# Last layer of a two-layer kernel: a place of its own for each quarter of the attention projection, and another order at both ends

## What was changed

`attention` no longer waits for its last stores and starts the loads of the first four weight blocks of `layer_end`, whose ring now lies outside of both phases. In `layer_end` the turning of the reciprocals comes behind the first hidden products; the old rows of quarter 0 are loaded last; the output bias is added by GpSimd after the first round of units rather than ahead of it; the first product of unit 1 stands ahead of unit 0's choosing. The two halves of quarter q of the attention output get a place of their own, in normed rows whose last use is over (quarter 3 in the place of the gate and up weights), and the reciprocals pass through the ring of the weights. The projection weights are split after unit 12's hidden products, quarter 0 is prepared between the chunks of unit 15, and its output stands between those of units 14 and 15. The core of the diff:

```diff
             body(0, True, False)
             with sp.Fori(1, QUADS - 1) as it:
                 body(it, False, False)
+            load_next(sp)
             body(QUADS - 1, False, True)
-            for i in range(OS):
-                sp.wait_ge(o_stored[i], 16 * (G * HEADS * B // OS))
 
         @block.tensor
...
         inv_t = sb("inv_t", [P, 2, P])
-        size = 4 * NC * W
-        o_raw = [nc.alloc_sbuf_tensor_at(f"o_raw{i}", [P, QUADS, 2, W], F32, offset=x_at + 2 * i * size) for i in range(2)]
-        inv_b = [nc.alloc_sbuf_tensor_at(f"inv_b{i}", [P, QUADS, W], F32, offset=x_at + (4 + i) * size) for i in range(2)]
-        wo_hi = nc.alloc_sbuf_tensor_at("wo_hi", [P, QUADS, D], F32R, offset=x_at + 6 * size)
-        wo_lo = nc.alloc_sbuf_tensor_at("wo_lo", [P, QUADS, D], F32R, offset=x_at + 7 * size)
-        o_hi = [nc.alloc_sbuf_tensor_at(f"o_hi{i}", [P, QUADS, W], F32R, offset=gu_at + i * size) for i in range(2)]
-        o_lo = [nc.alloc_sbuf_tensor_at(f"o_lo{i}", [P, QUADS, W], F32R, offset=gu_at + (2 + i) * size) for i in range(2)]
+        size = 4 * KD * W
+        place = [(x_at + q * size, x_at + (TT + q) * size) for q in range(TT)]
+        wo_hi, wo_lo = (nc.alloc_sbuf_tensor_at(n, [P, QUADS, D], F32R, offset=place[0][i]) for i, n in enumerate(("wo_hi", "wo_lo")))
+        place = place[1:] + [(gu_at, gu_at + size)]
+        o_sum, o_half = ([nc.alloc_sbuf_tensor_at(f"{n}{q}", [P, QUADS, W], F32, offset=place[q][i]) for q in range(TT)]
+                         for i, n in enumerate(("o_sum", "o_half")))
+        o_lo, o_hi = ([nc.alloc_sbuf_tensor_at(f"{n}{q}", [P, QUADS, W], F32R, offset=place[q][i]) for q in range(TT)]
+                      for i, n in enumerate(("o_lo", "o_hi")))
         p_gate = ps("e_p_gate", [P, 2, W])
         p_up = ps("e_p_up", [P, 2, W])
...
-        def bank(u, j):
-
-            if u < UNITS - 1 or (u - UNITS) % 2 == 0:
+        LAST = [("unit", u) for u in range(UNITS - 1)] + [("rows", 0), ("unit", UNITS - 1)] + [("rows", q) for q in range(1, TT)]
+        turn_of = {step: n for n, step in enumerate(LAST)}
+
+        def bank(n, j):
+
+            if n < UNITS - 1 or (n - UNITS) % 2 == 0:
                 return p_out[:, j]
             return (p_gate if j < 2 else p_up)[:, j % 2]
+
+        def free_after(q):
+
+            return NC * min(UNITS, TT * (NG - 1) + q + 2)
...
+            def load_inv(n):
+                q, quad = divmod(n, QUADS)
+                if n < RING:
+                    sp.wait_ge(raw_split, wo_item(n) + 1)
+                else:
+                    sp.wait_ge(divided, n - RING + 1)
+                for h in range(4):
+                    to = raw[E * h:E * h + E, n % RING].rearrange("p (i n) -> p i n", i=J)
+                    sp.dma_start(to, spread[TT * quad + q, h:h + 1].to_broadcast([E, J, P])).then_inc(inv_in[n % RING], 16)
+
             def load_o(q):
-                if q >= 2:
-                    sp.wait_ge(o_split, QUADS * (q - 1))
-                for half in range(2):
-                    sp.dma_start(o_raw[q % 2][:, :, half], o_dram[:, half, :, q * W:(q + 1) * W].rearrange("q p t -> p q t"))\
-                        .then_inc(o_in[q % 2], 16)
-                for quad in range(QUADS):
-                    for h in range(4):
-                        to = inv_b[q % 2][E * h:E * h + E, quad].rearrange("p (i n) -> p i n", i=J)
-                        sp.dma_start(to, spread[TT * quad + q, h:h + 1].to_broadcast([E, J, P])).then_inc(inv_in[q % 2], 16)
-
-            for k in range(RING):
-                load_raw(k)
+                sp.wait_ge(up_done, free_after(q))
+                for half, to in enumerate((o_sum[q], o_half[q])):
+                    sp.dma_start(to[:], o_dram[:, half, :, q * W:(q + 1) * W].rearrange("q p t -> p q t")).then_inc(o_in[q], 16)
+
+            def store(q):
+                for j in range(0, J, 2):
+                    a = slice(J * q + j, J * q + j + 2)
+                    sp.wait_ge(added, J * turn_of["rows", q] + j + 2)
+                    sp.dma_start(rows[:, a], res[:, a]).then_inc(stored[q], 16)
+
             sp.dma_start(bias[:], t["v_bias"]).then_inc(const_in, 16)
             sp.dma_start(b_row[:], t["bo"].to_broadcast([P, D])).then_inc(const_in, 16)
-            load_raw(RING)
+            for k in range(RING, 12):
+                load_raw(k)
+                if k in (6, 8, 10):
+                    load_res(k // 2 - 2)
             sp.wait_ge(inv_copied, 1)
             sp.dma_start(inv_dram.rearrange("(k p) n -> p k n", p=P), inv_t[:]).then_inc(inv_out, 16)
-            for k in range(RING + 1, 12):
-                load_raw(k)
-                if k % 2 == 0:
-                    load_res(k // 2 - 3)
-            load_res(3)
+            for semaphore in o_stored:
+                sp.wait_ge(semaphore, 16 * (2 * HEADS * B // len(o_stored)))
+            load_res(0)
             for k in range(12, 12 * NG + QUADS):
                 load_raw(k)
             sp.wait_ge(inv_out, 16)
-            sp.wait_ge(up_done, NC * UNITS)
-            for q in range(2):
+            for n in range(RING):
+                load_inv(n)
+            for q in range(TT):
                 load_o(q)
-            for q in range(TT):
-                if q >= 1 and q + 1 < TT:
-                    load_o(q + 1)
-                for j in range(0, J, 2):
-                    a = slice(J * q + j, J * q + j + 2)
-                    sp.wait_ge(added, J * (UNITS + q) + j + 2)
-                    sp.dma_start(rows[:, a], res[:, a]).then_inc(stored[q], 16)
+                if q == TT - 2:
+                    for n in range(RING, 2 * RING):
+                        load_inv(n)
+            for q in range(2, TT):
+                for n in range(RING * q, RING * q + RING):
+                    load_inv(n)
+                store(q - 2)
+            for q in range(2, TT):
+                store(q)
             for q in range(TT):
...
+            def add_bias(q):
+                if q == 0:
+                    pool.wait_ge(const_in, 32)
+                pool.wait_ge(added, J * (q + 1))
+                for j in range(J):
+                    i = J * q + j
+                    pool.tensor_tensor(res[:, i], res[:, i], b_row[:], ALU.add).then_inc(res_biased, 1)
...
                 if g == 0:
-                    pool.wait_ge(const_in, 32)
-                    for i in range(NT):
-                        pool.wait_ge(res_in[i // J], 16)
-                        pool.tensor_tensor(res[:, i], res[:, i], b_row[:], ALU.add).then_inc(res_biased, 1)
-            pool.wait_ge(up_done, NC * UNITS)
+                    add_bias(0)
+                    add_bias(1)
+                if g == 1:
+                    add_bias(2)
+                    add_bias(3)
+            pool.wait_ge(up_done, NC * (UNITS - TT + 1))
             for q in range(QUADS):
                 split(wo_item(q), wo_hi[:, q], wo_lo[:, q])
             for q in range(TT):
-                pool.wait_ge(o_in[q % 2], 32 * (q // 2 + 1))
-                o = o_raw[q % 2]
+                pool.wait_ge(o_in[q], 32)
                 for quad in range(QUADS):
-                    pool.tensor_tensor(o[:, quad, 0], o[:, quad, 0], o[:, quad, 1], ALU.add).then_inc(summed, 1)
+                    pool.tensor_tensor(o_sum[q][:, quad], o_sum[q][:, quad], o_half[q][:, quad], ALU.add).then_inc(summed, 1)
...
                     if j == 0:
                         pe.wait_ge(raw_split, wo_item(QUADS - 1) + 1)
-                        pe.wait_ge(o_split, QUADS * (q + 1))
-                    pe.wait_ge(added, J * (u - 2) + j + 1)
+                        pe.wait_ge(o_split, QUADS * (u + 1))
+                if n == UNITS - 1:
+                    pe.wait_ge(hid_done, NC * UNITS)
+                elif n:
+                    pe.wait_ge(added, J * (n - (1 if n < UNITS - 1 else 2)) + j + 1)
...
-            pe.wait_ge(inverted, 1)
-            for i in range(2):
-                mm = pe.transpose(p_out[:, 0, i * P:(i + 1) * P], total[:, i * P:(i + 1) * P], ident[:, :])
-            mm.then_inc(inv_turned, 1)
             for u in range(UNITS):
                 for c in range(NC):
                     hidden(u, c)
+                if u == 0:
+                    pe.wait_ge(inverted, 1)
+                    for i in range(2):
+                        mm = pe.transpose(p_out[:, 0, i * P:(i + 1) * P], total[:, i * P:(i + 1) * P], ident[:, :])
+                    mm.then_inc(inv_turned, 1)
                 if u == 1:
                     pe.wait_ge(inv_copied, 1)
                 if u:
                     for j in range(J):
                         output(u - 1, j)
-            for u in range(UNITS - 1, UNITS + TT):
+            for n in range(UNITS - 1, len(LAST)):
                 for j in range(J):
-                    output(u, j)
+                    output(n, j)
...
+                if u == 0:
+                    silu(1, 0)
+                    act.wait_ge(inv_turned, 1)
```

(45 more changed lines are left out.)

## The computation

```python
xn = _layernorm(x)
x = x + _L1_attn_ref(xn, ...) + _L1_ffn_ref(xn, ...)

def _L1_attn_ref(x, W_qkv, b_qkv, W_out, b_out):   # 16 heads of 32, causal
    ...
    attn = softmax(scores)
    out = einsum('bhqk,bkhe->bqhe', attn, v).reshape(b, l, d)
    return out @ W_out.T + b_out

def _L1_ffn_ref(x, w_gate, w_up, w_down):          # 512 -> 2048 -> 512
    h = silu(x @ w_gate) * (x @ w_up)
    return keep_2_largest_of_4(h) @ w_down
```

## The kernel as it stood

| | before |
|---|---|
| median of 3 runs | 1838.36 us |
| profiled execution, its own time | 1838.27 us |
| its span | 1836.5 us |
| TensorE matmuls busy | 1714.6 us, 93% |
| VectorE busy | 1049.9 us, 57% |
| ScalarE busy | 736.7 us, 40% |
| GpSimd busy | 252.6 us, 14% |

### One profiled run, no edit

The page is one execution under the profiler, slowest core; times in us unless marked ns, Lnnn a source line. Parts: engine busy times, 40 slices in busy tenths (PEclk is TensorE's granted clock), DMA queues, the critical chain, the costliest instruction groups (busy, mean ns, idle before and its releaser), DMA issues. The chain is left out here.

```text
span 1836.5 us, 24383 instructions
## 1 busy us (share of the span) xinstructions
PE 1714.6 (93%) x8366; PEld 1378.2 (75%) x8366; DVE 1049.9 (57%) x1795; ACT 736.7 (40%) x1528; POOL 252.6 (14%) x247
## 2 busy tenths in 40 slices
PE   6999999999999899979998999976999999999875
PEld 3767877878878778857776777765888888888664
DVE  3322546455324542579997999837464564654653
ACT  4412222222113422279998999912222222222210
POOL 3001202101100030100000000072211310310321
PEclk9999999999999999989999999988999999999987
DMA  7200211010100159624444444150000100100444
GB/s 280 87 12 0 69 35 50 25 41 29 29 29 24 46 195 292 247 77 114 120 123 124 134 135 131 34 196 0 24 24 24 41 18 12 47 24 1 115 114 138
DMA packets 75669, 149.61 MB, mean 81 GB/s; under 512 B 9497, under 2 KB 26521, under 8 KB 74018
## 3 DMA queue, kind: packets, MB, share of 16 engines
q1 hardware_dynamic: 75554, 148.17, 26.1%
HBM read 101.87 MB, written 46.27 MB: 81 GB/s over the span
## 5 line engine op out<-in xcount | busy, mean ns | idle before, releaser
L1512 DVE TENSOR_TENSOR pt_lo<-p_turn,pt_hi 128x512 fp32r<-128x512 f32 (+3 forms) x384 | 200.9, 549 | 25.1 <-ACT pt_hi L1487 18.2
L1505 DVE TENSOR_REDUCE row_top<-p_score 128x1 f32<-128x128 f32 (+7 forms) x256 | 189.3, 749 | 21.0 <-PE p_score L1439 20.7
L1479 ACT ACTIVATE prob<-p_score,row_top 128x128 f32<-128x128 f32 (+7 forms) x256 | 189.6, 744 | 8.0 <-DVE row_top L1505 5.9
L1487 ACT ACTIVATE pt_hi<-p_turn 128x512 fp32r<-128x512 f32 (+3 forms) x384 | 181.8, 492 | 12.5 <-issue 4.8
L1450 PE MATMUL p_turn<-ident,prob 128*128 128x128 f32 x1152 | 183.3, 278 | 3.4 <-DVE pt_lo L1512 3.1
L958 DVE TENSOR_TENSOR hid<-hid,p_up 128x512 f32<-128x512 f32 x64 | 44.0, 687 | 222.8 <-PE p_up L435 207.1
L1812 DVE TENSOR_TENSOR e_hid<-e_hid,e_p_up 128x512 f32<-128x512 f32 x64 | 44.0, 687 | 214.8 <-PE e_p_up L1702 213.6
L1465 PE MATMUL p_o<-pt_hi,v 128*128 128x512 f32 (+3 forms) x384 | 149.2, 396 | 4.0 <-ACT o_both L1495 3.2
L1450 PEld LDWEIGHTS p_turn<-ident,prob 128*128 128x128 f32 x1152 | 133.3, 142 | 17.2 <-DVE pt_lo L1512 4.0
L1437 PE MATMUL p_score<-stack 128*128 128x512 f32 (+3 forms) x384 | 129.5, 392 | 14.3 <-PEq L53 7.0
L705 ACT ACTIVATE hid<-p_gate 128x512 f32<-128x512 f32 x64 | 38.3, 598 | 222.2 <-PE p_gate L435 222.1
(11 more groups left out here) (271 smaller groups left out, 4021.2 us busy)
## 6 DMA issues: line engine op xcount, KB each, us to landing
stack<-qk_parked SPq DMA_DIRECT2D x256, 128.0 KB, 3.8
qk_parked<-qk SPq DMA_DIRECT2D x16, 1024.0 KB, 3.9
raw<-in_wgu SPq DMA_DIRECT2D x32, 256.0 KB, 2.9
v_parked<-v_out SPq DMA_DIRECT2D x16, 512.0 KB, 5.5
v<-v_parked SPq DMA_DIRECT2D x8, 1024.0 KB, 9.5
o_parked<-o_both SPq DMA_DIRECT2D x64, 128.0 KB
e_raw<-in_wgu SPq DMA_DIRECT2D x32, 256.0 KB, 2.7
o_raw<-o_parked SPq DMA_DIRECT2D x8, 1024.0 KB
```

The lines of the kernel that those rows point to most:

```text
L1479: act.activation(prob[r // QB][:, h % 2, r % QB, 0:width_of(r)], p_score[:, r % 2, 0:width_of(r)], ACT.Exp, bias=top[:, r:r + 1], accum_ou ...
L1487: act.activation(pt_hi[:, (BL * h + j) % PT, c0:W], p_turn[:, (BL * h + j) % TB, c0:W], ACT.Copy).then_inc(rounded, 1)
L1505: dve.tensor_reduce(top[:, r:r + 1], p_score[:, r % 2, 0:width_of(r)], AX_X, ALU.max, negate=True).then_inc(topped, 1)
L1512: dve.tensor_tensor(pt_lo[:, slot, c0:W], p_turn[:, (BL * h + j) % TB, c0:W], pt_hi[:, slot, c0:W].bitcast(F32), ALU.subtract).then_inc(sp ...
```

## Forecast, written ahead of the run

The prediction took the last layer as bound by TensorE, losing time only at its two ends: 23.4 us at the start (5.8 + 14.9 + 2.7) plus 39.8 at the end, 63.2 of 1838.4, gives 1775 us, range 1767 to 1788.

## On the chip

The edit saved 3.5% of the run time.

The changed kernel took 1774.6 us (median of 4 runs, 1772.19 to 1775.7) against 1837.86 us (median of 4) for the kernel before: ratio 0.965, 95% interval 0.9633 to 0.9667, so 63.3 us less. The profiled execution is the fastest of the four: 1772.19 us, span 1770.0.

The account below looks back on a forecast made before the run.

Parts of the forecast that it names:

- own places let each load go without waiting for an output: Kernel's end: each later quarter's own place frees its load, with over 20 us to its turn; part of 39.8 us.
- the 14.9 us wait goes, because the product stands ahead and because the bias adds are spread: Last layer's start: unit 1's first product no longer waits behind unit 0's choosing, slowed by GpSimd's bias adds; 14.9 us gained.
- low clock: Last layer's start: with the second gap gone, one loss from TensorE's clock 0.50 after idling goes too; 2.7 us gained.
- the entry, 5.8 us: Last layer's start: no store wait, products ahead of the reciprocal, four blocks in place; about 5 us stay, 5.8 gained.
- a gap of about 1 us before unit 15's output: Kernel's end: VectorE's about 3 us more ahead of unit 15's choosing may leave a 0 to 2 us gap; 1 taken.
- The feared way, broadcasts through the ring of four that come late inside unit 15,: Kernel's end: VectorE stands at late broadcasts, the 40.8 us stay, some 30 us added; about 1845 us, chance of slower 0.02.

## Review

### Why the prediction came out right in its sum, and where its steps were off

The prediction took the kernel as bound by TensorE, with idle time at two places only, and summed what the change frees: 23.4 us at the start and 39.8 us at the end, 1775 us in all. Measured: 1774.6 us against 1837.9. The traces split the last layer at three marks of VectorE: the entry runs from attention's last subtractions to the first product of hidden values, the middle from there to the last such product, the end from there to the last addition. Entry and middle, the prediction's start, gave 6.8 + 16.4 = 23.2 us and the end 40.9 us.

**Main cause of the outcome.** TensorE's idle time in the last layer went, and with it the low clock after each gap. The largest part, 28.8 us, are two waits for late quarters of the attention output, 12.0 and 12.4 us, with the low clock behind each. The quarters were late because their loads stood in SyncE's queue behind stores that waited for additions. With the loads put ahead of the stores alone, in the kernel before and with its two sets of buffers, the end shrank from 106.1 to 77.3 us and the kernel from 1837.6 to 1808.5 us. Next, 14.9 us come from GpSimd's 16 bias adds no longer running beside VectorE's choosing: spread alone in the kernel before, they shortened the middle from 511.7 to 496.9 us and the kernel from 1838.9 to 1823.4. The moved product adds 1.5 us. The rest of the end, about 12 us (77.3 - 65.2), goes with quarter 0 being prepared and put out early. Its output between those of the last two units, which covers unit 15's choosing, put back alone, cost 9.7 us in the changed kernel; the other 2.4 us were not tested alone. The last 6.8 us are the entry.

**Step: own places let each load go without waiting for an output.** This is the step that failed as a reason, though its size was right. It saw that the later quarters have 20 us to spare, but named the places as what frees them. With each quarter's own place kept and only the store of quarter 0 put ahead of the later loads, quarter 2 made TensorE wait 3.5 us again and the end grew by 5.4 us; with the shared buffers kept and only the queue's order changed, no wait for a later quarter was left. What the own place of quarter 0 does serve is its preparation during unit 15; whether shared buffers would do for that too was not tried.

**Step: the 14.9 us wait goes, because the product stands ahead and because the bias adds are spread.** Both were named, not weighed. Putting the product back alone cost 1.5 us; putting the bias adds back alone cost 11.0 us. All four combinations were run, and the middle took 511.7 us with neither step, 506.3 with the product ahead alone, 496.9 with the bias adds spread alone and 495.3 with both. So what a step is worth depends on the other: moving the product gives 5.4 us while the bias adds stand in one block and 1.5 once they are spread, and spreading gives 14.9 or 11.0. The spreading is the larger either way, and the product ahead does not take the wait away without it: 9.3 us of it stayed, at unit 1's second product.

**Step: low clock.** With the 14.9 us wait one stretch of low clock was to go, taken as 2.7 us from a window at the entry with clock 0.50. It was 1.5 us (16.4 - 14.9), so this term was sized too large. After the 9.3 us wait of the run with the bias adds back it was 1.7 (11.0 - 9.3), after the 7.2 us wait with quarter 0's output put back 2.5 (9.7 - 7.2), and after the two waits for late quarters 2.2 each (28.8 - 24.4 for both). In these runs the loss did not grow with the wait.

**Step: the entry, 5.8 us.** It gave 6.8: TensorE's waits there fell by 6.2 us (from 8.6 + 2.2 to 4.6), and the rest is low clock. The prediction named three reasons, and the traces give the gain to two of them. The first product of hidden values comes 10.75 us behind GpSimd's first split of the weights before (1214.07 - 1203.32) and 10.73 after (1204.74 - 1194.01), so the whole gain is the earlier split. These are GpSimd's rows for it, before and after:

```profile
1203.32 0.62 POOL L1661 TENSOR_SCALAR e_gu_hi<-e_raw 128x512 fp32r<-128x512 f32 x1 [441.77 <-DMA e_raw<-in_wgu]
```

```profile
1194.01 0.62 POOL L1682 TENSOR_SCALAR e_gu_hi<-raw 128x512 fp32r<-128x512 f32 x1 [435.41 <-POOLq L53]
```

The barrier opens 4.1 us earlier behind attention's last subtractions: VectorE's reciprocal, its first work behind it, starts at 1200.67 before and 1194.01 after, 9.0 and 4.8 us behind them. The other 2.7 us (1203.32 - 1200.67) were the wait for the first block of weights, which is now in place when the barrier opens. Letting the first products go ahead of the reciprocal shows no gain of its own, for the wait for the split ended last in both kernels. In the changed kernel the reciprocal is done at 1195.8 us (1194.01 + 1.75) and the first split at 1196.0, so this order can be worth little there, well under a microsecond by these times (an estimate); no run put it back. That the 4.1 us are the wait for attention's last stores fits the change, but no run undid it alone. The entry varies by a microsecond or so from run to run: 14.0 to 15.6 us in the five traces with the new start, 20.7 to 22.4 in the three with the old. With the old start and the bias adds in one block, entry and middle also trade: 22.4 + 511.7 us in one trace, 20.7 + 513.3 in another.

**Step: a gap of about 1 us before unit 15's output.** None came. Unit 15's low parts were done at 1718.1 us, 18.0 us behind the last product, although GpSimd's sums stretched the four subtractions of them from 2.48 to 5.77 us; TensorE's two outputs ahead of it last 21.8.

**The feared way, broadcasts through the ring of four that come late inside unit 15,** did not happen: between 1700 and 1766 us TensorE was busy 65.22 of 66 us at clock 1.00.

The Trainium skill, in "SBUF — State Buffer", sections "SBUF: two separate sides" and "Who interferes with whom", says that VectorE and GpSimd share one pair of ports, which one instruction holds as a lock, and that a VectorE operation with two inputs in SBUF contends with a GpSimd operation that reads SBUF. The traces agree: operations of the choosing with two such inputs went from 0.42 to 1.40 us and from 0.69 to 1.77 beside GpSimd's adds of 1.53 us each (24.48 / 16), while the product, with one operand in TensorE's accumulators, stayed at 0.69.

### What to carry to other kernels

When a load comes late, look first at the queue that issues it: a store that waits for a result holds up every load behind it, and putting the loads ahead of the stores was worth 29 us where more memory looked like the remedy. Before an engine's slow stretch is taken as given, see what GpSimd does in it; moving 24 us of bias adds out from beside a chain that TensorE waits for was worth 11 to 15 us without a change in the amount of work. A wait that is left can be covered by independent work prepared early, as quarter 0's output covers unit 15's choosing here.

### What the runs showed of the hardware that was not expected

GpSimd beside VectorE costs VectorE more than half its pace for some operations: an operation on 128x512 bf16 with two inputs in SBUF went from 0.42 to 1.40 us, over three times as long. The four subtractions for the low parts (f32, two inputs in SBUF) took 2.48 us together alone and 5.77 us beside GpSimd's sums in the changed kernel, harmlessly, since TensorE had other work; with quarter 0's output put back behind unit 15's they took 6.75 us, and TensorE waited for them. The sixteen broadcast loads of 64 KB of a quarter kept SyncE's queue for 9.1 to 10.6 us in the kernel before and 8.9 to 9.2 us in the changed one, so their place in the order counts like that of a wait.
